# A sequential momentum scan kept in rows instead of on partitions

## The diff under test

The error stays in rows (32 rows for each chunk of channels, 8 of them the batches). VectorE multiplies it there by eps, also kept in rows, to `g_row`; four matmuls of 32 rows each with `block_ones` spread g over all partitions into four banks. VectorE takes u (the inner product of g with the old momentum) from there and updates the momentum, which is held transposed only (`m_t`, two buffers), so the outer product on GpSimd, the transposes and ScalarE's copy are gone. eps and x are brought into rows by TensorE for two steps at a time (`pair_rows`); y is turned by VectorE once per two steps. Trace, root and its square move to ScalarE; the norm's powers, the block-diagonal expansions and the records to GpSimd. z and the output weights are loaded in another order of channels, and the broadcast of k through memory is gone. The core of the diff (TensorE and VectorE in the step):

```diff
@@ tensor, one step @@
-                    pe.wait_ge(mb_ready, LEAD + t)
                     pe.wait_ge(wbd_ready, LEAD + t)
                     for c in range(C):
-                        last = mm(e_bank[32 * c:32 * c + B, 0:P], w_bd[:, :], m_b[:, c, :], start=False, stop=True,
-                                  skip_group_check=True)
+                        last = mm(e_bank[32 * c:32 * c + 2 * B, 0:P], w_bd[par][:, :], m_old[:, c, :], start=False,
+                                  stop=True, skip_group_check=True)
                     last.then_inc(err_ready, 1)
-                    minus_x(t)
-                    to_inner()
-                    s_update((0,))
-                    pe.wait_ge(g_ready, t + 1)
-                    for c in range(C):
-                        last = mm(mg_bank[32 * c:32 * c + B, 0:P + B], m_g[:, c, N, :], ...)
-                    s_update((1, 2))
-                    mm(sp_bank[:, 0:N + 1], spread_u[:, :], u_row[:, :], ...)
-                    s_update((3,)).then_inc(s_ready, 1)
-                    turn_m(0)
-                    for c in range(1, C - 1):
-                        turn_m(c)
-                    mm(g2_bank[:, 0:N], gram_bd, gram[:, :], ...)
-                    turn_m(C - 1).then_inc(mt_ready, 1)
-                    base_terms(now[par][:, F_KQ.start:F_KQ.start + 32])
+                    pe.wait_ge(g_ready, t + 1)
+                    for c in range(C):
+                        last = mm(bank[c][:, 0:P], block_ones[32 * c:32 * c + ROWS, :], g_row[32 * c:32 * c + ROWS, :],
+                                  start=True, stop=True)
+                    last.then_inc(gs_ready, 1)
+                    pe.wait_ge(mg_ready, t + 1)
+                    pe.wait_ge(gsq_ready, t + 1)
+                    mm(y1_bank[:, 0:2], block_ones[:, :], mg_gg, start=True, stop=True).then_inc(gg_ready, 1)
+                    pe.wait_ge(pbd_ready, LEAD + t)
+                    pe.wait_ge(sb_ready, LEAD + t)
+                    s_update(m_old, (0, 1, 2))
+                    pe.wait_ge(eye_ready, t + 1)
+                    mm(up_bank[:, 0:N], block_ones[:, :], u_eye[:, :], start=True, stop=True).then_inc(ur_ready, 1)
+                    s_update(m_old, (3,)).then_inc(s_ready, 1)
+                    pe.wait_ge(gram_ready, t + 1)
+                    mm(y1_bank[:, N:2 * N], k_bd, gram[:, :], start=True, stop=True).then_inc(y1_ready, 1)
+                    pe.wait_ge(mb_ready, t + 1)
+                    if par == 1:
+                        pair_rows()
+                    pe.wait_ge(sb_ready, LEAD + t + 1)
+                    base_terms(next_rows(par, ROWS))
+                    mg_rows(next_rows(par, 2 * B), m_t[par], 1 - par)
+                    pe.wait_ge(bd_ready, t + 1)
+                    mm(up_bank[:, 2 * N:3 * N], gram_bd, gram[:, :], start=True, stop=True).then_inc(gram2_ready, 1)
@@ vector, one step, new @@
+                dve.wait_ge(err_ready, t + 1)
+                v.scalar_tensor_tensor(g_row[:, :], e_bank[:, 0:P], phase[:, par:par + 1], eps_row[:, :], ...).then_inc(g_ready, 1)
+                v.tensor_tensor_reduce(junk_g[:, :], e_bank[:, P + par * P:2 * P + par * P], g_row[:, :], ..., mg_col).then_inc(mg_ready, 1)
+                dve.wait_ge(gs_ready, t + 1)
+                v.tensor_tensor_reduce(junk_u[:, :, :], spread_banks[:, :, 0:P], m_t[1 - par][:, :, :], ..., u_col).then_inc(u_ready, 1)
+                v.scalar_tensor_tensor(u_eye[:, :], col_mask, u_col, gg_row[:, :], ...).then_inc(eye_ready, 1)
+                v.scalar_tensor_tensor(m_t[par][:, :, :], spread_banks[:, :, 0:P], now[par][:, F_COL], m_t[1 - par][:, :, :],
+                                       ALU.mult, ALU.add).then_inc(mb_ready, 1)
+                v.scalar_tensor_tensor(gram[:, :], up_bank[:, 0:N], now[par][:, F_COL], gram_u[:, :], ...).then_inc(gram_ready, 1)
+                v.tensor_tensor_reduce(junk2[:, :], gram[:, :], now[par][:, F_NEXT], NS_B, a_first, ..., a_col).then_inc(a_ready, 1)
+                v.reciprocal(r5, n5).then_inc(r5_ready, 1)
+                v.tensor_tensor_reduce(junk[:, :], y1_bank[:, N:2 * N], gram[:, :], NS_C, first, ..., y2_col).then_inc(y2_ready, 1)
+                v.tensor_scalar(w_bd[1 - par][...], batch_mask, y2_col, r5, ...).then_inc(wbd_ready, 1)
+                v.scalar_tensor_tensor(q_one[:, :], gram_in[:, :], n2, up_bank[:, 2 * N:3 * N], ...).then_inc(q1_ready, 1)
@@ helper of TensorE, new @@
+            def pair_rows():
+                for c in range(C):
+                    mm(eps_bank[32 * c:32 * c + ROWS, :], eps_in[:, c, :], ident[:, :], start=True, stop=True)
+                for c in range(C):
+                    last = mm(e_bank[32 * c:32 * c + ROWS, 0:P], x_in_rows[:, c, :], ident[:, :], start=True, stop=False, ...)
+            def mg_rows(k_t, m_old, half):
+                for c in range(C):
+                    mm(e_bank[32 * c:32 * c + 2 * B, P + half * P:2 * P + half * P], k_t, m_old[:, c, :], ...)
@@ scalar, one step, new @@
+                a(junk_a[:, :], g_row[:, :], ACT.Square, accum_out=gg_col).then_inc(gsq_ready, 1)
+                a(gg_row[:, :], rec_t[:, F_ROW], ACT.Copy, scale=gg_col).then_inc(ggrow_ready, 1)
+                a(trace1, bank[6][:, 0:1], ACT.Identity, scale=rec_t[:, F_TWICE], bias=trace).then_inc(trace1_ready, 1)
+                a(trace, bank[6][:, 1:2], ACT.Relu, scale=rec_t[:, F_KK], bias=trace1).then_inc(trace_ready, 1)
+                a(root, trace, ACT.Sqrt).then_inc(root_ready, 1)
+                a(n2, root, ACT.Square, bias=rec_t[:, F_TINY]).then_inc(n2_ready, 1)
+                a(a_first, rec_t[:, F_KA], ACT.Copy, scale=n2).then_inc(afirst_ready, 1)
+                copy_s(t)
+                a(first, a_col, ACT.Copy, scale=n2).then_inc(first_ready, 1)
+                ...
+                a(q_now[:, :], q_one[:, :], ACT.Copy, scale=r5).then_inc(q_ready, 1)
@@ gpsimd, one step @@
-                    nc.gpsimd.tensor_tensor(outer[:, :, :], spread(g_a, 2, N), spread(ks_all[...], 1, C), ALU.mult)
-                    nc.gpsimd.tensor_tensor(flat_m, flat_m, outer[:, 1:C, :], ALU.add).then_inc(ma_ready, 1)
+                next_record(1 - par, t + 1)
+                pt(k_bd[:, :, :], spread(now[par][:, F_KQ.start:F_KQ.start + B], 1, N), block_mask[:, :, :], ALU.mult).then_inc(kbd_ready, 1)
+                if par == 1:
+                    next_pair(i + 1)
+                pt(u_row[:, :], now[par][:, F_ROW], u_col.broadcast_to([P, N]), ALU.mult).then_inc(rowu_ready, 1)
+                pt(gram_u[:, :], u_row[:, :], gram[:, :], ALU.add).then_inc(gramu_ready, 1)
+                pt(n4, n2, n2, ALU.mult)
+                pt(n1, root, now[par][:, F_TINY], ALU.add).then_inc(n4_ready, 1)
+                pt(n5, n4, n1, ALU.mult).then_inc(n5_ready, 1)
+                pt(eye_n[:, :], eye_ab[:, :], n2.broadcast_to([P, N]), ALU.mult).then_inc(eyen_ready, 1)
+                pt(gram_bd[:, :, :], spread(gram[:, :], 2, B), mask_cb[:, :, :], ALU.mult).then_inc(bd_ready, 1)
+                pt(gram_in[:, :], gram[:, :], eye_n[:, :], ALU.add).then_inc(in_ready, 1)
+                if par == 1:
+                    gate_rows(i)
+                pool.wait_ge(q_ready, t + 1)
+                pool.wait_ge(s_ready, t + 1)
+                pt(p_bd[:, :, :], spread(q_now[:, :], 2, B), mask_b[:, :, :], ALU.mult).then_inc(pbd_ready, 1)
```

More of the change, by code:

```diff
@@ L27 @@
 ARENA = 21504
-TURN = 8
+TURN = 14
 LEAD = 2
+PAIR = 2
+ROWS = 32
+NCONST = 24
+TABS = 7
+ZEROED = 18
 NEG = 1e9
@@ L56, in sem @@
             return ctx.enter_context(nc.semaphore(name))
-        bank = [ctx.enter_context(nc.psum_tensor(f"bank{i}", [P, 512], F32)) for i in range(8)]
+        spread_banks = ctx.enter_context(nc.psum_tensor("spread_banks", [P, C, 512], F32))
+        bank = ([spread_banks[:, i, :] for i in range(C)]
+                + [ctx.enter_context(nc.psum_tensor(f"bank{i}", [P, 512], F32)) for i in range(C, 8)])
         ident = sb("ident", [P, P])
-        neg_ident = sb("neg_ident", [P, P])
         ones = sb("ones", [P, P])
@@ L113, in field @@
             return slice(at_rec[0] - n, at_rec[0])
-        MASKS = N
-        F_COL, F_TRACE, F_ROW, F_NEXT = field(1), field(N + 1), field(N), field(N)
-        F_AK, F_TINY, F_KQ = field(1), field(1), field(2 * B)
+        F_KQ, F_COL, F_ROW, F_NEXT = field(ROWS), field(1), field(N), field(N)
+        F_TINY, F_KA, F_KK, F_TWICE = field(1), field(1), field(1), field(1)
         REC = at_rec[0]
-        rec = table(L, REC)
+        rec = table(L + 1, REC)
         assert t_at[0] <= E * EW
-        now_all = [sb(f"now{i}", [P, MASKS + REC + 2 * B]) for i in range(2)]
-        now = [x[:, MASKS:] for x in now_all]
+        now_all = [sb(f"now{i}", [P, B + REC]) for i in range(2)]
+        now = [x[:, B:] for x in now_all]
         arena = sb("arena", [P, ARENA])
-        ks_all = arena[:, 0:L * BN].rearrange("p (t n) -> p t n", t=L)
-        m_g = sb("m_g", [P, C, N + 1, B])
         m_b = sb("m_b", [P, C, P])
```

(209 more changed lines are left out.)

327 lines of the change are left out of this document (122 added, 205 removed).

## The program it belongs to

```python
def step(carry, inp):
    S, m = carry
    xi, ki, qi, di = inp
    eps = di / (1.0 + di * sum(ki * ki))
    err = S @ ki - xi
    m = 0.9 * m + (eps * err)[:, None] * ki[None, :]
    S = S - newton_schulz(m)
    y = S @ qi
    return (S, m), y

def newton_schulz(G):            # one step; a, b, c = 3.4445, -4.775, 2.0315
    X = G.T / (norm(G) + 1e-07)
    A = X @ X.T                  # 16 x 16
    return (a * X + (b * A + c * (A @ A)) @ X).T
```

## Baseline

| | |
|---|---|
| time, median of 3 (lowest to highest) | 1311.21 us (1310.8 to 1312.32) |
| span of the profiled execution | 1310.1 us |
| PE / VectorE / ScalarE / GpSimd busy | 1187.4 / 815.3 / 331.3 / 441.8 us |
| scan, first to last `to_inner` | 98.56 to 865.84 us |
| 400 to 700 us (scan): PE / VectorE / ScalarE / GpSimd busy | 284.44 / 213.71 / 63.47 / 146.42 us |
| granted TensorE clock, 400 to 700 us | 0.59 |
| chain that ended last, whole span | PE 70%, VectorE 17%, ScalarE 6%, issue 5% |

### Profiler output for the unedited kernel

One profiled execution on the slowest core, in us unless ns is written; L12 is line 12 of the kernel. 1 busy time (PEld: TensorE's weight loads), 2 busy tenths in 40 slices (PEclk: granted clock), 3 DMA queues, 4 the chain that ended last, 5 costly groups with the idle time before them and its releaser, 6 DMA issues.

```text
span 1310.1 us, 25223 instructions
## 1 busy us (share of the span) xinstructions
PE 1187.4 (91%) x7419; PEld 793.8 (61%) x7419; DVE 815.3 (62%) x3916; ACT 331.3 (25%) x679; POOL 441.8 (34%) x755
## 2 busy tenths in 40 slices
PE   4869999999999999999999999998999999899993
PEld 2336666666666666666666666675666666655552
DVE  5496777677776777777677677754666555542224
ACT  1161212122121221212212122102444444431221
POOL 0004445544455444544445544420111111120112
PEclk9885656556665566566566556579999999979997
DMA  3027000000000000000000000005000000510112
GB/s 125 1 105 292 0 0 0 0 0 0 0 0 0 0 0 0 0 0 0 0 0 0 0 0 0 0 1 210 19 19 18 18 18 0 208 62 17 36 44 73
DMA packets 12392, 41.41 MB, mean 32 GB/s; under 512 B 3073, under 2 KB 6897, under 8 KB 10545
## 3 DMA queue, kind: packets, MB, share of 16 engines
q1 hardware_dynamic: 10256, 35.61, 7.5%
q0 software_dynamic: 2112, 5.51, 1.3%
HBM read 37.38 MB, written 5.56 MB: 33 GB/s over the span
## 4 chain that ended last, share of the span: by engine, by line
PE 70%; DVE 17%; ACT 6%; issue 5%; DMA 2%; POOL 0%; POOLq 0%; DVEq 0%; SPq 0%; ACTq 0%
PE bank L494 14%; PE bank L591 7%; PE bank L530 5%; PE bank L516 5%; PE bank L541 3%; ACT m_b L1292 3%; PE bank L575 3%; PE bank L549 3%; PE bank L484 3%; PE bank L489 3%; PE bank L599 3%; PE bank L762 2%; PE bank L537 2%; PE bank L729 2%; PE bank L787 2%
## 5 line engine op out<-in xcount | busy, mean ns | idle before, releaser
L494 PE MATMUL bank<-m_b,p_bd 128*128 128x128 f32 x904 | 297.4, 457 | 0.5 <-ACT m_b L1292 0.5
L494 PEld LDWEIGHTS bank<-m_b,p_bd 128*128 128x128 f32 x904 | 219.1, 316 | 47.7 <-issue 46.7
L1440 POOL TENSOR_TENSOR outer<-m_g,arena 128x512 f32<-128x512 f32 x112 | 141.1, 1260 | 274.3 <-DVE m_g L947 274.3
L1286 ACT ACTIVATE cols<-cols 128x1 f32<-128x1 f32 x112 | 22.7, 203 | 514.1 <-DVE cols L969 514.1
L541 PE MATMUL bank<-ident,m_g 128*128 128x128 f32 x448 | 144.1, 419 | 0.0
L1447 POOL TENSOR_TENSOR m_g<-m_g,outer 128x384 f32<-128x384 f32 x112 | 123.7, 1104 | 8.8
L1059 DVE TENSOR_REDUCE arena<-bank 112x1 f32<-112x375 f32 x128 | 70.0, 547 | 79.3 <-PE bank L591 78.5
L591 PE MATMUL bank<-tables,arena 128*112 128x375 f32 x256 | 104.6, 492 | 9.3 <-ACT arena L1318 7.1
L541 PEld LDWEIGHTS bank<-ident,m_g 128*128 128x128 f32 x448 | 101.1, 241 | 13.1 <-POOL m_g L1447 9.9
L1466 POOL TENSOR_TENSOR arena<-tables,small 128x448 f32<-128x448 f32 x32 | 29.8, 933 | 219.1 <-PE bank L591 177.2
L1292 ACT COPY m_b<-bank 128x512 f32<-128x512 f32 x112 | 65.6, 586 | 94.1 <-PE bank L541 94.1
(11 more groups left out here) (235 smaller groups left out, 2139.3 us busy)
## 6 DMA issues: line engine op xcount, KB each, us to landing
tables<-in_w_r SPq DMA_DIRECT2D x8, 1536.0 KB, 11.3
arena<-ks_dram SPq DMA_DIRECT2D x4, 1792.0 KB, 11.4
arena<-in_ctx_t SPq DMA_DIRECT2D x8, 375.0 KB, 3.1
rows_dram<-in_c_zero SPq DMA_DIRECT2D x1, 1792.0 KB, 16.5
arena<-rows_dram POOLq DMA_DIRECT2D x14, 128.0 KB, 2.3
out_dram<-w_out POOLq DMA_DIRECT2D x14, 128.0 KB, 2.0
arena<-in_w_shared SPq DMA_DIRECT2D x1, 1536.0 KB, 7.6
mask_i<-in_mask SPq DMA_DIRECT2D x8, 187.5 KB, 3.8
```

Of the source, the lines that this page charges most:

```text
L494: last = mm(st_bank[:, c * P:(c + 1) * P], flat_p, m_b[:, c, :], start=False, stop=False, skip_group_check=True)
L1440: nc.gpsimd.tensor_tensor(outer[:, :, :].rearrange("p c (n b) -> p c n b", b=B), spread(g_a, 2, N), spread(ks_all[:, bass.ds(t, 1), :].rea ...
```

## A guess before measuring

TensorE's time was taken to bound the scan's 112 steps: 2.06 us off, about 2.2 on, some 0.25 of old waits gone, net about -0.1 a step, -11 in the scan, 5 to 10 at the start; predicted 1290 us, range 1215 to 1375.

## Timing with the edit

Slower: a run takes 1.4% more time than it did.

The changed kernel takes 1330.07 us (median of four runs, 1326.91 to 1331.86) against 1311.01 us, a ratio of 1.0142 with a 95% interval of 1.0127 to 1.0157: slower by 1.4%.

The account below looks back on a forecast made before the run.

Parts of the forecast that it names:

- the direction: The changed kernel against the kernel before: faster 0.54, same 0.07, slower 0.39.
- four transposes: Transposes of the momentum on TensorE in each step, removed: about 1.1 us off (three take 0.80).
- minus_x and to_inner: TensorE work in each step, removed: 0.96 us off, from the start of L484 to the next L494.
- old waits: TensorE's waits for g, w_bd and the momentum copy in each step: some 0.25 us fall away or hide.
- the spreading of g: Row-tiled matmuls added in each step, priced like the eight column-tiled instructions of L530: 0.57 us to the next group.
- two more small products: Small 128-wide products added to TensorE in each step, priced by L537 at about 0.3 us each.
- the wait for g: TensorE's bare wait in each step: a VectorE pass of 0.29 us, with two handoffs some 0.45 us.
- the pair's rows: Rows of eps and x, eight instructions each per two steps, added on TensorE: about 0.55 us per step.
- the state update: Eight TensorE instructions in each step, which stay, at about 0.26 us each.
- the clock may move either way: Granted clock of TensorE, near 0.59 before: may rise or fall when TensorE has a wait inside the step.
- The rival that was named: Row-tiled matmuls do not overlap: eight times 0.26 us instead of 0.57, about 1.5 us more per step, 1450 us.
- The start: Ahead of the scan: the round trip of k through memory is lost, an estimated 5 to 10 us gained.

## Review

### Why the prediction was wrong

**Main cause.** At the clock level at which the scan spends most of its time, the new step is no shorter. TensorE runs at its lower level (1.2 GHz) for 83% of the scan before the change and for 84.5% after it, and there a step takes 7.08 us (even) and 7.49 us (odd), against 7.11. What left TensorE's stream came back as other instructions and as a bare wait of 0.56 to 0.65 us a step for g. The measured 1330 us lies inside the forecast range, which was made wide for the clock; the sum and the direction were wrong.

**What the wait is worth.** With one idle 128x128 product put into that wait the changed kernel took 1269 us instead of 1330, its steps at each clock level no shorter, the lower level holding for only 58.9% of the scan. The same product at a place without a wait made it 1367 us at an unchanged clock (0.57 from 400 to 700 us).

**The sum per step.** The prediction took off 2.06 us (1.1 for four transposes, 0.96 for minus_x and to_inner) and 0.25 of old waits, put 2.2 on, and came to -0.1 us a step. Measured at the lower level it is +0.17 on the mean of even and odd steps, and +0.08 over the scan, 8.8 us in all, where -11 was forecast. The step that failed is this sum, first of all the size of what is added (slots from a group's start to the next group's, at the lower level):

- the spreading of g, priced at 0.57 us like eight column-tiled instructions, takes 0.74;
- two more small products, priced at 0.3 us each, have slots of 0.45 and 0.51, from their start to that of the next group; leaving the first out shortened each step by 0.43;
- the wait for g, priced at 0.45, is 0.56 to 0.65;
- the pair's rows, priced at 0.55 a step, take 0.43, but in even steps the place they leave is a wait of 0.36 for ScalarE's copy of S, which was not in the sum.

Together these make the step about 0.75 us longer than forecast. Gains that the sum had too small or not at all bring some 0.6 of it back: the four transposes had held 1.30 us and not 1.1, the eight instructions of the state update take 2.00 instead of 2.26, and the base terms (the product with S) 0.43 instead of 0.59.

**Work that had cost nothing.** The prediction counted the transposes as time on the path and said GpSimd's outer product hid behind it. With three of the four transposes left out of the kernel before, the step at the lower level was 7.18 us, not 6.2 (7.11 less the 0.91 from the first transpose to the next product): they lay under VectorE's chain from the Gram matrix to its block-diagonal form gram_bd. In the changed kernel that chain is another one, and the wait for gram_bd fell from 31.3 us to 1.7 (weights of the Gram product, 300 to 800 us), so there the place of the transposes did come free, and the added work took it. A start-to-start difference on the engine that looks full was read as a price; what it is worth shows only when it is asked which wait would end last without it.

**The clock.** The prediction mentioned that the clock may move either way, as a reason for a wide range, and then priced all at one level. It is the largest lever found here. Three runs that left work out had no stretch of the scan at the upper level: 1350 us without three transposes (kernel before), 1346 without the pair's rows and 1326 without the small product (changed kernel). In the last two the steps at the lower level were shorter than the changed kernel's, and still little or nothing was gained. Why the wait for g matters to the clock is not shown. The kernel before has no such wait and was at the lower level for 83% of its scan; the run without the small product opened no wait and still lost the upper level. Each edit also changes the length of a step, and so when its instructions fall; and the three runs that left work out multiply other values (without the three transposes, three quarters of the transposed momentum are zeros). No run separates these.

The Trainium skill, page "TensorE: Matmul & The Clock Gate", section on the HAM clock gate, says that a gate passes half or all of the clock's pulses by how busy TensorE has lately been. The traces agree in part: where a wait was opened (without the transposes, without the pair's rows) the clock was 0.50, and where the wait for g was filled 0.68 to 0.74; but without the small product no wait was opened, and it was 0.50 too. They also show that the busy time of the profile does not tell it: the kernel before, busy for 284 of 300 us, had 0.59, and with the extra product, 297 of 300 us in one stretch, 0.50.

**The rival that was named.** The row-tiled matmuls were feared to run one after another like full ones and to give 1450 us. They do overlap: eight of them take 0.74 us where six full ones take 1.42. The Trainium skill, page "TensorEngine Tiling (Array Packing)", section on key properties, says that tiles load weights and multiply in parallel; the trace agrees with that 0.74.

**What held.** TensorE's stream sets the new step: leaving a product out of it or putting one into it where there is no wait moved the step at the lower level by 0.43 us either way. The start, from which the prediction expected 5 to 10 us, did not gain: the first g comes 3.3 us later, as its eps rows pass through VectorE, GpSimd, TensorE and ScalarE first, and the round trip of k through memory had hidden under VectorE's tables, which end at 98 us in both kernels. Another 2.5 us are lost between attention and the end, which the change does not touch; in one stretch there the same 32 products took 8.74 us at a granted clock of 0.82, after 7.16 us at 1.00, which is 1.6 of the 2.5.

### What to carry to other kernels

Before pricing work on a nearly full TensorE, read at which clock level each stretch ran, and compare steps at the same level; an idle product in a short bare wait inside a loop can pay (61 us here for 112 waits of 0.6 us), so it is worth a run. Put it where the trace shows a wait: at places with little or none it cost about 30 us in the changed kernel and over 50 in the kernel before. A slot on a busy engine is not a price: leave the work out alone, and see whether the next instruction moves up.

### What was not expected of the hardware

- Leaving TensorE work out made the kernel slower twice (1311 to 1350 us, 1330 to 1346) and gained 4 us of 45 once, as the granted clock fell from 0.57 or 0.59 to 0.50 for the whole scan.
- The upper level shortens a step less than by half: the even step of the changed kernel went from 7.08 to 5.02 us, as the passes of the other engines keep their length (VectorE's pass that forms g took 0.35 us at both levels, ScalarE's copy of S 0.59 and 0.57). The wait for g is even longer there in share: error rows to spreading 0.99 us, of which the rows need 0.34.
- What the chip counts to grant the upper level stays open: neither the profile's busy time nor the number of products orders these runs.
